# Rank look-up of an edge sort: ranks copied out of the matmul bank by ScalarE, positions looked up from the copy and summed one step later

**Profiler page.** The page is one execution under the profiler, slowest core; times in us unless marked ns, Lnnn a source line. Parts: engine busy times, 40 slices in busy tenths (PEclk is TensorE's granted clock), DMA queues, the critical chain, the costliest instruction groups (busy, mean ns, idle before and its releaser), DMA issues. The chain is left out here.

```text
span 5155.1 us, 110090 instructions
## 1 busy us (share of the span) xinstructions
PE 4027.2 (78%) x22656; PEld 3301.2 (64%) x22657; DVE 3414.4 (66%) x9196; ACT 1790.0 (35%) x5526; POOL 3298.2 (64%) x3524
## 2 busy tenths in 40 slices
PE   6788888488987888878888556776977878568886
PEld 3466666377876667766677455665766667346665
DVE  7677777477756677666776666775237777746555
ACT  0444444121122332323332200002236667257774
POOL 0355555577756777667776577764677777237775
PEclk9799999799998999989999776888978888767777
DMA  1233333765524544245442286761364334544444
GB/s 43 91 109 108 108 109 105 144 170 145 164 78 143 150 131 143 86 132 157 131 144 79 83 281 196 235 207 46 125 116 112 103 102 102 41 106 109 108 108 99
DMA packets 633706, 637.83 MB, mean 124 GB/s; under 512 B 314750, under 2 KB 537284, under 8 KB 633540
## 3 DMA queue, kind: packets, MB, share of 16 engines
q0 software_dynamic: 149568, 384.54, 27.3%
q1 hardware_dynamic: 385988, 197.34, 14.5%
q10 hardware_dynamic: 97984, 54.35, 3.5%
HBM read 468.18 MB, written 166.84 MB: 123 GB/s over the span
## 5 line engine op out<-in xcount | busy, mean ns | idle before, releaser
L970 POOL DMA_INDIRECT G<-h_dram,idx x1572 | 1616.0, 1028 | 525.5 <-issue 370.3
L1130 PE MATMUL ps_e<-nnw,attT 128*128 128x256 f32 x2358 | 749.9, 402 | 127.4 <-DVE prodm L1222 58.9
L1142 PEld LDWEIGHTS ps_a<-hotm,msg 128*128 128x128 f32 x4716 | 692.5, 196 | 232.0 <-DVE arena L1229 97.9
L1142 PE MATMUL ps_a<-hotm,msg 128*128 128x128 f32 x4716 | 738.8, 285 | 118.9 <-DVE arena L1229 115.5
L1229 DVE TENSOR_TENSOR arena<-ps_a,arena 128x256 f32 x1404 | 587.0, 418 | 224.5 <-issue 125.8
L765 POOL DMA_INDIRECT rec_dram<-rec,pos x392 | 378.6, 966 | 520.9 <-ACT rec L629 454.3
L1177 ACT ACTIVATE msg<-prodm 128x256 f32<-128x256 f32 x786 | 327.4, 417 | 748.8 <-DVE prodm L1222 663.6
L970 POOL DMA_INDIRECT G<-feat_dram,idx x420 | 405.4, 965 | 281.8 <-POOLq L241 154.1
L970 POOL DMA_INDIRECT arena<-rel_dram,idx x468 | 459.4, 982 | 156.1 <-issue 98.8
L787 POOL DMA_INDIRECT rec_dram<-now,to x396 | 384.4, 971 | 183.1 <-POOL to L784 101.5
L1130 PEld LDWEIGHTS ps_e<-nnw,attT 128*128 128x128 f32 x2358 | 370.3, 197 | 179.1 <-DVE prodm L1222 99.1
(11 more groups left out here) (344 smaller groups left out, 7984.9 us busy)
## 6 DMA issues: line engine op xcount, KB each, us to landing
gate<-rec_dram SPq DMA_DIRECT2D x126, 384.0 KB
msg_dram<-msg ACTq DMA_DIRECT2D x360, 128.0 KB, 4.8
G<-msg_dram SPq DMA_DIRECT2D x300, 128.0 KB
rel_dram<-stage SPq DMA_DIRECT2D x25, 1040.0 KB
G<-h_dram,idx POOLq DMA_INDIRECT x1572
at<-edge_attr SPq DMA_DIRECT2D x98, 112.0 KB
attT<-attT_dram SPq DMA_DIRECT2D x74, 144.0 KB, 2.7
h_dram<-hs SPq DMA_DIRECT2D x75, 128.0 KB, 1.7
```

Source lines behind the costliest of these rows:

```text
L970: pool.indirect_dma_start(G[:, n % width, :], None, table, bass.IndirectOffsetOnAxis(ap=idx[:, which, n:n + 1], axis=0)).then_inc(sem(f"sw ...
L1130: t.matmul(ps_e[s % BANKS][:], attT[:, s // HU, s % HU, :], nnw[:], start=True, stop=True).then_inc(sem("ew"), 1)
L1142: last = t.matmul(ps_a[s % BANKS][:, h, :], of[:, h * P:(h + 1) * P], hot[:, s, :], start=True, stop=True)
```

**Timings so far.**

- time, median of 3: 5155.12 us
- the profiled execution's own time: 5157.01 us
- its span in the trace: 5155.1 us
- busy, share of the span: PE 78%, VectorE 66%, ScalarE 35%, GpSimd 64%
- scatters of the sort loop (L765), first to last start: 186.1 to 901.2 us, so about 7.30 us a group
- 400 to 600 us, inside the loop: PE 175.61 us busy, VectorE 148.97, ScalarE 88.14, GpSimd 104.79, granted clock 1.00
- GpSimd's scatters (L765): 0.97 us each, 4 a group

**Computes.**

```python
gate = sigmoid(silu(edge_attr_64 @ W1 + b1) @ W2 + b2)      # per edge, 64 -> 256 -> 256
msg  = gate * h[src]
aggr = segment_sum(msg, dst)
```

**Modification.** ScalarE copies the whole bank (128x400) into `prod` in the odd step and signals `looked_up`. VectorE's look-up works on the copy, in the odd step behind silu; its two sums and the placing of the records come one step later, in the next group's even step behind silu. The flag `BIG`, which the sort stage wrote into the record for rows beyond the full chunks, is dropped; the attention stage treats all units as it treated those of the back part.

```diff
@@ -52,7 +52,6 @@
 NU = SEAM * U + KD // BACK * U
 NC1 = SEAM * U + KD // BACK * FRONT
 KEPT = 5
-BIG = 1 << 15
 NC2 = round_up((E + (P - 1) * KS) // P, U3)
 TURNS1, TURNS2 = NU // U, NC2 // U3
 SG = 4
@@ -314,7 +313,7 @@
                 diag2 = sb(ctx, "diag2", [P, 2, KD])
                 moved = sb(ctx, "moved", [P, SG, KD])
                 left_end = sb(ctx, "left_end", [P, 1])
-                madd = sb(ctx, "madd", [P, 2, NMETA, SG])
+                madd = sb(ctx, "madd", [P, NMETA, SG])
                 empty2 = sb(ctx, "empty2", [P, EMPTY2, REC2])
                 small = sb(ctx, "small", [P, 12])
                 idle_row = sb(ctx, "idle_row", [P, 1])
@@ -610,6 +609,12 @@
                                 act.wait_ge(sem("aT"), upto(n))
                                 act.wait_ge(sem("z"), upto(n - 2))
                                 nc.scalar.copy(aT[:, s % 2, :], ps_t[:]).then_inc(sem("aT_sb"), 1)
+                                if s % 2 == 1:
+                                    b = s // 2
+                                    act.wait_ge(sem("before"), i * 2 + b + 1)
+                                    act.wait_ge(sem("summed"), i * 2 + b + 1)
+                                    nc.scalar.copy(prod[:, b, :, :], ps_r[:]).then_inc(sem("looked_up"), 1)
                             if c1:
                                 n, i, s = c1
                                 act.wait_ge(sem("z"), upto(n))
@@ -696,21 +701,16 @@
                     def _(dve):
                         v = nc.vector
                         dve.sem_inc(sem("counted"), 2)
+                        dve.sem_inc(sem("summed"), 2)
                         credit(dve, "silu")
                         for c0, c1 in walk(nc.vector, NG // 2, 0, 1, width=PAIRS):
-                            if c0:
+                            if c0 and c0[2] % 2 == 0:
                                 n, i, s = c0
                                 b = s // 2
                                 g = i * 2 + b
-                                cols = ds(g * SG, SG)
-                                if s % 2 == 0:
-                                    dve.wait_ge(sem("counted"), g + 1)
-                                    one_hot_keys(g, b).then_inc(sem("hot"), 1)
-                                else:
-                                    dve.wait_ge(sem("looked_up"), g + 1)
-                                    v.tensor_reduce(posf[:, b, 0, :], prod[:, b, :, 0:KD], AX.X, ALU.add)
-                                    v.tensor_reduce(posf[:, b, 1, :], prod[:, b, :, KD:K], AX.X, ALU.add).then_inc(sem("summed"), 1)
+                                dve.wait_ge(sem("counted"), g + 1)
+                                one_hot_keys(g, b).then_inc(sem("hot"), 1)
                             if c1:
                                 n, i, s = c1
                                 dve.wait_ge(sem("sig"), upto(n))
@@ -719,37 +719,39 @@
                                     last = v.scalar_tensor_tensor(silu[:, s % 2, h, :, :], ps_z[s % 2][:, :, h * P:(h + 1) * P],
                                                                   b1[:, h:h + 1], sig[:, s % 2, h, :, :], ALU.add, ALU.mult)
                                 last.then_inc(sem("silu"), 1)
-                            if c0:
+                            if c0 and c0[2] % 2 == 1:
                                 n, i, s = c0
                                 b = s // 2
                                 g = i * 2 + b
+                                left = prod[:, b, :, 0:KD]
+                                dve.wait_ge(sem("looked_up"), g + 1)
+                                v.tensor_tensor(moved[:], left, thr[:, 0:1, :].to_broadcast([P, SG, KD]), ALU.is_ge).then_inc(sem("moved"), 1)
+                                dve.wait_ge(sem("moved"), g * 4 + 1)
+                                v.tensor_tensor(moved[:], moved[:], thr[:, 1:2, :].to_broadcast([P, SG, KD]), ALU.mult).then_inc(sem("moved"), 1)
+                                dve.wait_ge(sem("moved"), g * 4 + 2)
+                                v.tensor_tensor(left, moved[:], left, ALU.add).then_inc(sem("moved"), 1)
+                                dve.wait_ge(sem("moved"), g * 4 + 3)
+                                v.tensor_tensor(prod[:, b, :, :], prod[:, b, :, :], OK[:, b, :, :], ALU.mult).then_inc(sem("moved"), 1)
+                            if c1 and c1[2] % 2 == 1:
+                                n, i, s = c1
+                                b = s // 2
+                                g = i * 2 + b
                                 cols = ds(g * SG, SG)
-                                if s % 2 == 0:
-                                    dve.wait_ge(sem("hot"), g + 1)
-                                    dve.wait_ge(sem("before"), g + 1)
-                                    left = ps_r[:, :, 0:KD]
-                                    v.tensor_tensor(prod[:, b, :, KD:K], ps_r[:, :, KD:K], OK[:, b, :, KD:K], ALU.mult)
-                                    v.tensor_tensor(moved[:], left, thr[:, 0:1, :].to_broadcast([P, SG, KD]), ALU.is_ge).then_inc(sem("moved"), 1)
-                                    dve.wait_ge(sem("moved"), g * 3 + 1)
-                                    v.tensor_tensor(moved[:], moved[:], thr[:, 1:2, :].to_broadcast([P, SG, KD]), ALU.mult).then_inc(sem("moved"), 1)
-                                    dve.wait_ge(sem("moved"), g * 3 + 2)
-                                    v.tensor_tensor(moved[:], moved[:], left, ALU.add).then_inc(sem("moved"), 1)
-                                    dve.wait_ge(sem("moved"), g * 3 + 3)
-                                    v.tensor_tensor(prod[:, b, :, 0:KD], moved[:], OK[:, b, :, 0:KD], ALU.mult).then_inc(sem("looked_up"), 1)
-                                else:
-                                    dve.wait_ge(sem("summed"), g + 1)
-                                    if not isinstance(i, int):
-                                        for j in range(SG):
-                                            dve.wait_ge(sem(f"sw_rec{b * SG + j}"), i * OUTS)
-                                    v.scalar_tensor_tensor(madd[:, b, 0, :], posf[:, b, 0, :], left_end[:, 0:1], behind[:, cols], ALU.is_lt, ALU.mult)
-                                    v.tensor_scalar(madd[:, b, 2, :], posf[:, b, 0, :], left_end[:, 0:1], float(BIG), ALU.is_lt,
-                                                    ALU.mult).then_inc(sem("flagged"), 1)
-                                    v.tensor_tensor(pos[:, b, :], posf[:, b, 0, :], trash1[:, cols], ALU.add)
-                                    v.tensor_tensor(place2[:, cols], posf[:, b, 1, :], trash2[:, cols], ALU.add)
-                                    dve.wait_ge(sem("flagged"), g + 1)
-                                    v.tensor_tensor(rec[:, b, :, WMETA:WMETA + NMETA], m1[:, :, cols].rearrange("p f c -> p c f"),
-                                                    madd[:, b, :, :].rearrange("p f c -> p c f"), ALU.add).then_inc(sem("placed"), 1)
+                                dve.wait_ge(sem("moved"), g * 4 + 4)
+                                v.tensor_reduce(posf[:, b, 0, :], prod[:, b, :, 0:KD], AX.X, ALU.add)
+                                v.tensor_reduce(posf[:, b, 1, :], prod[:, b, :, KD:K], AX.X, ALU.add).then_inc(sem("summed"), 1)
+                                dve.wait_ge(sem("summed"), g + 3)
+                                if not (isinstance(i, int) and i == 0):
+                                    for j in range(SG):
+                                        dve.wait_ge(sem(f"sw_rec{b * SG + j}"), i * OUTS)
+                                v.scalar_tensor_tensor(madd[:, 0, :], posf[:, b, 0, :], left_end[:, 0:1], behind[:, cols],
+                                                       ALU.is_lt, ALU.mult).then_inc(sem("flagged"), 1)
+                                v.tensor_tensor(pos[:, b, :], posf[:, b, 0, :], trash1[:, cols], ALU.add)
+                                v.tensor_tensor(place2[:, cols], posf[:, b, 1, :], trash2[:, cols], ALU.add)
+                                dve.wait_ge(sem("flagged"), g + 1)
+                                v.tensor_tensor(rec[:, b, :, WMETA:WMETA + NMETA], m1[:, :, cols].rearrange("p f c -> p c f"),
+                                                madd[:].rearrange("p f c -> p c f"), ALU.add).then_inc(sem("placed"), 1)
                     @block.gpsimd
                     def _(pool):
@@ -1597,18 +1599,19 @@
                             front, back = late_meta[:, :, 0:FRONT, :], late_meta[:, :, FRONT:U, :]
                             step = Chain(dve, sem("chain"))
-                            mask = row[:, NC1:NU].rearrange("p (t j) -> p t j", j=BACK)
-                            over = LG[:, 0:KD, 0].rearrange("p (t j) -> p t j", j=BACK)
-                            v.tensor_scalar(idx[:, 1, 0:SEAM * U], meta[:, 0:SEAM * U, 2], float(NOBODY), None, ALU.min)
```

(16 more changed lines are left out.)

**Forecast.** A new one-group cycle through VectorE's look-up and keys to PE's L676 was to bound the sort loop: 8.0 us against 7.30, 0.7 us times 98, about 70 us added, giving 5226 us, between 5180 and 5260.

**After the run.** New time over old: 1.0138, so slower.

The kernel takes 5228.52 us, the median of 6 runs (5218.18 to 5231.5), against 5155.86 in the same number of runs of the kernel before (5145.29 to 5159.69). The ratio is 1.0138, with a 95% interval of 1.0124 to 1.0153. The profiled execution has a span of 5223.4 us, 68.3 more than before.

A forecast was written before the change was run, and what follows sets the result against it.

The forecast's parts named there:

- The gain that was forecast: PE's wait at L682 in the sort loop: ScalarE's copy, about 0.50 us, could release it some 0.35 us earlier.
- The cycle: Sort loop, even gate to next even gate through rank copy, sigmoids, silu, look-up, keys, L676: 8.2 us, less overlaps 8.0.
- Two terms: In the sort loop's one-group chain: VectorE's four look-up operations, 2.1 us, and ScalarE's rank copy, 0.50 us.
- Two sizes: PE stands over a microsecond at L676; the sort loop adds 0.7 us times 98, about 70 us.
- the wider index arithmetic of the attention stage: In the attention stage, after the change: costs a microsecond or two.
- The sums and the placing: In the sort loop: they move one step later, into VectorE's idle time, and the scatters have room.
- The rival: VectorE runs ahead, keys reach L676 in time, only earlier L682 counts: 5121 us; faster by over 0.2% given 0.11.

**Why the prediction was right.**

**The main cause.** The kernel became slower, 5155.86 to 5228.52 us, because VectorE's look-up, 2.0 us long, now stands in program order between silu and the making of the next group's one-hot keys. PE needs the keys for its next accumulation and stands 0.97 us for them in every group. Moving only the keys ahead of silu, into 2 us in which VectorE was idle, took that wait away: a group went from 8.00 to 6.97 us, and the kernel to 0.9945 of the time before (1.0138 with the keys behind the look-up). The copy by ScalarE was in place in both. PE's own work and its waits add up to a group in all three kernels: 6.43 + 0.90 us before (7.32 measured), 6.47 + 0.56 + 0.97 after (8.00), 6.41 + 0.56 with the keys moved (6.97).

**The gain that was forecast came.** The prediction had ScalarE's copy release PE's second accumulation, the one behind the look-up, 0.35 us earlier than VectorE's last look-up operation had. PE's wait there fell from 0.90 to 0.56 us. The copy took 0.51 us for a forecast of 0.50, read from a narrower and a wider operation of ScalarE.

**The cycle was the right one, and its length came out, in part because two errors offset.** The prediction followed one group from gate to gate over rank copy, sigmoid, silu, look-up, keys and accumulation, and added the terms to 8.2 us, less 0.2 for overlaps: 8.0. The timeline has 8.01 and the scatters 8.00. The overlaps are larger than those 0.2: the sigmoid starts 0.38 us behind the copy's start, not 0.50, the look-up 0.79 behind silu's, not 0.9, and the look-up takes 2.00, not 2.1. Against them stands a hand-over that had no term, from the sigmoid on ScalarE to silu on VectorE: 0.99 us from start to start, where the sigmoid's own 0.84 had been counted. That these nearly cancel is luck, though of 0.15 us a group at most. Two terms were also lengthened by themselves: one more look-up operation made the loop 47.1 us longer (98 times 0.48), a second copy 51.3.

**Two sizes were a little off.** The prediction had PE stand over a microsecond for the keys; it was 0.97. It added 0.7 us times 98, about 70 us; the loop grew by 0.68 a group, 66.5 us between first and last scatter, and its start came 2.4 us later. It gave the wider index arithmetic of the attention stage a microsecond or two; behind the sort loop the two traces differ by under a microsecond, so no such cost shows.

**The sums and the placing show no cost.** They came a step later, as the prediction had them, while VectorE had idle time. The scatters kept their length (median 958 ns, 962 before), and GpSimd's waits in the loop remain almost all for the gate: one, of 2.1 us, was for the placing (400 to 900 us). No run moved the sums and the placing alone.

**The rival fell.** It had VectorE run far enough ahead for the keys to be in time, at 5121 us. VectorE can't run ahead, since its silu waits for the sigmoid (129.1 us from 400 to 900 us), and what stands behind silu starts no earlier. The Trainium skill, page "PSUM — Partial Sum Buffer", section "Engine vs sequencer instructions", says that the queues of VectorE and ScalarE are strict FIFO. The trace agrees: VectorE idles 1.96 us ahead of silu, with the keys of the next group not begun.

A step in the experiments did miss. The kernel before with only the copy added, in the even step, and the look-up made from it, was expected at 7.1 us a group and took 6.71, the kernel 0.9892 of the time before. The chain there spans two groups, 13.41 us, where it had been set against one.

**What to carry to other kernels.**

When work moves to another place in an engine's program, look at what stands behind it there as well as at who waits for it: 2 us of look-up ahead of 0.7 us of keys cost PE 0.97 us a group, more than the 0.34 us that the earlier release gave. An engine with idle time can be the one that is late; here VectorE waited 2 us in a group for the sigmoid, ahead of silu, and not at all between silu and the keys. Close a cycle by adding start-to-start times from one instruction to the same one later, and count how many groups have passed. To see what is left to win, set the bottleneck engine's own work beside its waits: with the keys moved, 0.56 of 6.97 us was still the wait for the copy.

**What was not expected of the hardware.**

Nothing of the chip itself: the operations took what rows of the same width had shown, and the granted clock was 1.00, its upper level, from 240 to 800 us in both kernels, although PE waited more. The prediction's sum of durations, 8.18 us, overstated the cycle by 0.17. ScalarE and VectorE begin an operation about 0.1 us ahead of the end shown for the one before, where no wait lies between (copy 501.00 to 501.51, sigmoid from 501.38), and a hand-over from one engine to the other takes some of that back (the sigmoid's end at 502.24, silu from 502.37).
